# Writing out the expert loop of an attention-and-experts block, and moving weight loads, row scatters and the first two experts' work around its last heads

## The chip, the cores and the metric

One core of one Trainium2 chip. The metric is the device time of one execution in microseconds (us); lower is better. The core's engines are PE (TensorE, the matmuls), DVE (VectorE), ACT (ScalarE), POOL (GpSimd) and SP (SyncE, which here only issues DMA transfers). Each runs its own program in order and waits on semaphores.

## The reference

2048 tokens (8 sequences of 256) of width 256 are normalised; attention with 16 heads of width 16 and a mixture of 64 experts (6 per token, width 176) with a shared expert (width 352) are both applied to the normalised rows, and added to the input.

```
xn = layernorm(x)                                  # (8, 256, 256)
qkv = xn @ w_qkv.T + b_qkv                         # heads 16 x 16
attn = softmax(q @ k.T / 4) @ v  ->  @ w_o.T + b_o
scores = softmax(xn @ gate_w.T)                    # 64 experts
topk_w, topk_ids = top_k(scores, 6); topk_w /= sum(topk_w)
routed = sum over experts e of a token: topk_w * (silu(xn @ Wg_e) * (xn @ Wu_e)) @ Wd_e
shared = (silu(xn @ Sg) * (xn @ Su)) @ Sd
out = x + attn + routed + shared
```

## The kernel before, in words

Every float product is made of three matmuls on split operands (`product`, lines 660 to 662): high by high, high by low, low by high. ACT makes the high part (`..H`), DVE the low part (`..L`). So each operand of TensorE passes ACT, then DVE.

**Stages.** First layer norm, router, projections and the shared expert (up to some 128 us). Then a loop in Python over slots `n` = 0 to 140 (`SLOT_END`), one per head (`HEADS` = 128): `scores_t(n)` makes a head's scores on PE, `prob(n)` their exponentials on ACT (line 1194), `weigh(g)` weighs the values of four heads (line 763), `natural` and `norm` bring the result back, and `extra(n)` puts projections of later sequences, transposes of maxima (`mT`), and the output product of a finished sequence (`out_proj`) at fixed slots. Maxima of heads are taken 17 heads ahead; `maxima_move(hb)` moves those of eight heads by a small DMA from `mTs` into a row of `QS` (line 348), and `scores_t` of every eighth slot waits for it. Batch b's queries and keys are moved by `qk_move(b)` (line 430).

**Routing.** Each token's row (with its experts and weights, tile `XE`) is scattered by POOL into 256 rows per expert in device memory (`slot_rows`, line 595): 96 indirect DMAs. POOL also has to make the low parts `qlo` and `klo` of batches 3 to 7 (line 546), and the scatters stand between those: 8 before each `qlo`, 4 before each `klo`, the remaining 36 behind the last. When all have landed SP loads the rows of the first four experts (`load_rows`, line 376, into `xin`). The weights of an expert (352 KB `wgu`, 176 KB `wd`) are loaded by `load_w` (lines 363 and 364) into one of four buffers of `raw`.

**Experts.** For expert c: `rows_t` (transposes, line 922), `up` in two halves (352 columns, tiles `GH`, `GL`, `xTH`, `xTL`), `silu` (ACT, line 1220), `mul` (DVE, line 1628), `act_t` (line 943), `down` (256 columns, `DH`, `DL`, `aTH`, `aTL`), `weighted` (ACT, line 1249, tile `y`), and `add` (POOL, line 622): two indirect DMAs that add into `out` for even and into `sums` for odd experts. `weights_of` (DVE, line 1651) takes the expert's row numbers `ids` and weights `wcol`. `step(i, c)` overlaps expert c's up products with expert c-1's down products. Experts 0 and 1 are begun in the slots: rows of expert 0 at slot 122 (`X0_SLOT`), everything else from slot 131 (`UP0_SLOT`) on. Experts 0 to 7 and 56 to 63 are written out; those between run in a hardware loop of six turns of eight on each engine (SP and POOL: seven).

Two of the waits that the prediction speaks of, `add` on POOL counting `y_free` up at line 620 only once the add before the previous one has landed:

```
def weights_of(i, c):                       # DVE
    s = c % 4
    wait(y_free, BODY * i + c - 2)
    nc.vector.tensor_copy(ids[:, s, :], xin[:, s, :, C_TOK].bitcast(i32))
def add(i, c):                              # POOL
    pool.wait_ge(y_ok, 2 * BODY * i + (2 * c + 2))
    pool.wait_ge(added[n], 32 * (BODY // CHAINS) * i + 32 * (c // CHAINS))
    pool.sem_inc(y_free, 1)
```

## Time and profile before

| what | value |
|---|---|
| three runs | 606.83 us median (604.56 to 607.55) |
| the profiled execution | 605.47 us, span 603.8 us |
| busy in the span | PE 86%, PE weight loads 75%, DVE 74%, ACT 63%, POOL 62% |
| DMA | 120.8 MB, mean 200 GB/s |
| TensorE clock granted, mean | 0.95 of full speed |
| the chain that ended last, by engine | PE 25%, issue 20%, POOL 19%, DMA 12%, DVE 9% |

The span runs from the first to the last instruction; the execution's own time is 1.67 us longer. Busy shares are averages over stages with different limits, so the prediction reads each stage by itself. PE's clock has two levels, 0.5 (1.2 GHz) and 1.0 (2.4 GHz); a value between is a mean over a stretch that has both.

### The profile page before, as it was taken

The numbers are of one execution on the slowest core, as the hardware profiler recorded it, in microseconds if no ns is written. First come the engines' busy times: TensorE is split into PE (matmuls) and PEld (weight loads), VectorE is DVE, ScalarE is ACT, GpSimd is POOL, SyncE is SP. The second block draws the span as 40 slices with busy tenths as digits, with TensorE's granted clock in tenths as the row PEclk, the third lists the DMA queues.
The fourth block names the chain that finished last, engine by engine and source line by source line (L and its number), as shares of the span: only waits on it lengthen the run. The fifth ranks groups of instructions, "written<-read, shape, count | busy, mean of one in ns | idle before, by whom it ended". The sixth has DMA issues, their size and how long they took to land.

```text
span 603.8 us, 13462 instructions
## 1 busy us (share of the span) xinstructions
PE 520.4 (86%) x4058; PEld 455.6 (75%) x4058; DVE 447.0 (74%) x1087; ACT 382.7 (63%) x811; POOL 375.5 (62%) x314
## 2 busy tenths in 40 slices
PE   1696898799999999895789999999999999999930
PEld 1485887676667666553589999999999999999920
DVE  5876879766766776672379898988888888888810
ACT  2456212237766776475468888888888888888810
POOL 2278734552776667774047777777777776777760
PEclk9997989889999999898989999999999999999965
DMA  8899993044886687764079999999999999999637
GB/s 269 302 256 297 276 340 126 1 116 98 186 179 161 163 203 181 228 201 140 19 188 233 242 250 223 232 247 217 238 236 235 235 233 236 235 225 234 139 44 139
DMA packets 89759, 120.83 MB, mean 200 GB/s; under 512 B 13757, under 2 KB 65918, under 8 KB 89460
## 3 DMA queue, kind: packets, MB, share of 16 engines
q1 hardware_dynamic: 66404, 92.19, 54.3%
q0 software_dynamic: 23312, 28.10, 24.7%
q8 instruction: 23, 0.38, 0.3%
q14 instruction: 20, 0.16, 0.1%
HBM read 58.99 MB, written 54.79 MB: 188 GB/s over the span
## 4 chain that ended last, share of the span: by engine, by line
PE 25%; issue 20%; POOL 19%; DMA 12%; DVE 9%; SPq 6%; ACT 5%; POOLq 1%; DVEq 0%; ACTq 0%
DMA out<-y,ids 8%; PE bank L660 7%; POOL out L622 6%; POOL slot_rows L595 6%; POOL sums L622 6%; PE bank L662 5%; PE bank L661 5%; SPq L403 4%; DVE mx L1565 2%; PE bank L747 2%; ACT full L1131 2%; PE bank L763 1%; ACT EX L1194 1%; DMA QS<-qhi 1%; PE bank L731 1%
## 5 line engine op out<-in xcount | busy, mean ns | idle before, releaser
L622 POOL DMA_INDIRECT out<-y,ids x64 | 104.6, 1635 | 67.5 <-ACT y L1249 39.6
L622 POOL DMA_INDIRECT sums<-y,ids x64 | 100.9, 1576 | 32.7 <-issue 26.9
L595 POOL DMA_INDIRECT slot_rows<-XE,posi x96 | 93.3, 972 | 35.2 <-issue 35.2
L1565 DVE TENSOR_REDUCE mx<-bank 128x2 f32<-128x512 f32 x128 | 84.6, 689 | 35.7 <-PE bank L731 28.1
L1194 ACT ACTIVATE EX<-bank 128x512 f32<-128x512 f32 x128 | 72.1, 600 | 39.2 <-PE bank L747 38.5
L660 PE MATMUL bank<-GH,xTH 128*128 128x352 f32 x256 | 93.2, 364 | 0.8 <-DVE xTL L1342 0.8
L662 PE MATMUL bank<-GH,xTL 128*128 128x352 f32 x256 | 82.8, 324 | 0.0
L661 PE MATMUL bank<-GL,xTH 128*128 128x352 f32 x256 | 82.2, 321 | 0.0
L660 PE MATMUL bank<-DH,aTH 88*128 88x256 f32 x256 | 74.4, 291 | 6.2 <-DVE aTL L1342 6.0
L662 PE MATMUL bank<-DH,aTL 88*128 88x256 f32 x256 | 73.2, 286 | 0.0
L661 PE MATMUL bank<-DL,aTH 88*128 88x256 f32 x256 | 73.2, 286 | 0.0
L1342 DVE TENSOR_TENSOR GL<-raw,GH 128x704 fp32r<-128x704 f32 x64 | 57.0, 891 | 20.2 <-ACT GH L1216 20.1
L1249 ACT ACTIVATE y<-bank,wcol 128x256 f32<-128x256 f32 x128 | 53.8, 471 | 12.2 <-PE bank L662 12.1
L1220 ACT ACTIVATE sg<-bank 128x176 f32<-128x176 f32 x128 | 40.7, 318 | 30.3 <-PE bank L662 26.0
L660 PEld LDWEIGHTS bank<-DH,aTH 88*128 88x128 f32 x256 | 49.3, 193 | 9.7 <-DVE aTL L1342 5.8
L747 PE MATMUL bank<-QS,KS 49*128 49x256 f32 x256 | 49.4, 316 | 6.0 <-ACT EX L1194 3.4
L1216 ACT ACTIVATE GH<-raw 128x704 fp32r<-128x704 f32 x64 | 50.0, 782 | 0.0
L661 PEld LDWEIGHTS bank<-DL,aTH 88*128 88x128 f32 x256 | 49.7, 194 | 0.0
L662 PEld LDWEIGHTS bank<-DH,aTL 88*128 88x128 f32 x256 | 49.7, 194 | 0.0
L660 PEld LDWEIGHTS bank<-GH,xTH 128*128 128x128 f32 x256 | 48.7, 190 | 1.1 <-DVE xTL L1342 1.1
L1342 DVE TENSOR_TENSOR xTL<-bank,xTH 128x512 fp32r<-128x512 f32 x64 | 43.8, 684 | 7.7 <-ACT xTH L1233 7.5
L747 PEld LDWEIGHTS bank<-QS,KS 49*128 49x128 f32 x256 | 34.7, 191 | 19.1 <-issue 6.2
(162 smaller groups left out, 1404.7 us busy)
## 6 DMA issues: line engine op xcount, KB each, us to landing
raw<-wgu SPq DMA_DIRECT2D x64, 352.0 KB
slot_rows<-fill SPq DMA_DIRECT2D x64, 272.0 KB, 6.6
xin<-slot_rows SPq DMA_DIRECT2D x64, 272.0 KB, 4.8
raw<-wd SPq DMA_DIRECT2D x64, 176.0 KB
QS<-qhi SPq DMA_DIRECT2D x32, 128.0 KB
KS<-khi SPq DMA_DIRECT2D x32, 128.0 KB, 4.7
sums<-fill SPq DMA_DIRECT2D x9, 256.0 KB, 5.8
base<-x SPq DMA_DIRECT2D x4, 512.0 KB, 8.9
```

Source lines behind the costliest of these rows:

```text
L595: pool.indirect_dma_start(xs_d, bass.IndirectOffsetOnAxis(ap=posi[:, i:i + 1], axis=0), XE[:, i // K, :], None).then_inc(scat_in, 16)
L622: pool.indirect_dma_start(sums[n], bass.IndirectOffsetOnAxis(ap=ids[:, c % 4, j:j + 1], axis=0), y[:, c % 4, j, :], None, bounds_check=TOK ...
L660: pe.matmul(dst, lhsT=lh, rhs=rh, start=first, stop=False)
L661: pe.matmul(dst, lhsT=lh, rhs=rl, start=False, stop=False)
L662: return pe.matmul(dst, lhsT=ll, rhs=rh, start=False, stop=last)
L747: last = pe.matmul(PB[T_B[n % 2]][:, j * SEQ:(j + 1) * SEQ], lhsT=KS[b % 3][lo:lo + 3 * HD + 1, k, j * P:(j + 1) * P], rhs=QS[b % 3][lo:lo ...
L1194: nc.scalar.activation(EX[g % 2][:, n % 4, :], PB[T_B[n % 2]][:, :], ACT.Exp, scale=SCALE)\
L1216: nc.scalar.activation(GH[c % 2][:, :], raw[:, o:o + GO], ACT.Copy).then_inc(guH_ok, 1)
L1220: nc.scalar.activation(sg[:, c % 2, j, :], PB[2 * (c % 2) + j][:, 0:F], ACT.Silu)\
L1249: nc.scalar.activation(y[:, c % 4, j, :], PB[OT_B[c % 2]][:, j * D:(j + 1) * D], ACT.Copy, scale=wcol[:, c % 4, j:j + 1]).then_inc(y_ok, 1)
L1342: return nc.vector.tensor_tensor(dst, src, raw32(hi), ALU.subtract)
L1565: nc.vector.tensor_reduce(mx[:, b % 2, :, h], s_bank(n)[:, :] .rearrange("p (j n) -> p j n", j=2), AX.X, ALU.max, negate=True)\
```

## The change

- **Experts written out:** the hardware loops over experts on all five engines become straight code (they are Python loops now).
- **Row numbers and weights of eight experts:** `ids` and `wcol` get eight places instead of four, and `weights_of(c)` waits for `y_free` of four experts earlier.
- **Scatters:** 12 before the first `qlo`, 9 before each later one, 4 before each `klo`; 28 are left behind the last `klo`.
- **Weight loads:** those of experts 0 and 1 stand behind the small transfer of maxima they stood ahead of (start of round 5 of SP's loop instead of end of round 4), those of 2 and 3 behind the maxima transfer of round 6.
- **Second maxima:** `maxima_move(1)` stands ahead of batch 2's query moves instead of between them and the key moves; SP waits there until these maxima are made.
- **First two experts:** rows of experts 0 and 1 at slots 120 and 122, up products of expert 0 at 123 and 125, of expert 1 at 127 and 128, low and high parts of both `wd` at slots 125 and 126, both `act_t` at 133, both `down` at 135, each with banks of their own (`x_bank`, `at_bank`).
- **Bias tile:** `bv2` and `pick` are 128 rows high instead of 33, the added rows zero.

```diff
-    bv2 = sb("bv2", [33, D], f32r)
-    pick = sb("pick", [33, P], f32r)
+    bv2 = sb("bv2", [P, D], f32r)
+    pick = sb("pick", [P, P], f32r)
-    ids = sb("ids", [P, 4, 2], i32)
+    ids = sb("ids", [P, BODY, 2], i32)
...
-    G0_SLOT, X0_SLOT, UP0_SLOT = HEADS - 16, HEADS - 6, HEADS + 3
+    G0_SLOT, X0_SLOT = HEADS - 16, HEADS - 8
     def x_bank(i, c):
-        return PB[(S_B[1], T_B[0])[c] if isinstance(i, int) and i == 0 and c < 2 else A_B[0]]
+        return PB[(OT_B[1], OT_B[1], S_B[1])[c] if i == 0 and c < 3 else A_B[0]]
+    def at_bank(i, c):
+        return PB[(S_B[0], T_B[0])[c] if i == 0 and c < 2 else A_B[1]]
...
             for dst, parts, ready, landed in ((QS[s], (0, 1, 0), stg_q, q_in[s]), (KS[s], (2, 2, 3), stg_k, k_in[s])):
+                if b == 2 and landed is q_in[s]:
+                    maxima_move(sp, 1)
                 sp.wait_ge(ready, b + 1)
-                if landed is k_in[s] and b >= 2:
+                if b >= 3 and landed is k_in[s]:
                     maxima_move(sp, 2 * b - 3)
...
         for b in range(B + 1):
             if 2 * b + 2 < 2 * B:
                 maxima_move(sp, 2 * b + 2)
+            if b in (B - 3, B - 2):
+                for e in range(2 * (b - B + 3), 2 * (b - B + 3) + 2):
+                    load_w(sp, e, 0, e)
...
-            if b in (B // 2, B // 2 + 1):
-                for e in range(2 * b - B, 2 * b - B + 2):
-                    load_w(sp, e, 0, e)
...
-        with sp.Fori(1, E // BODY, 1) as i:
+        for i in range(1, E // BODY):
...
-        BEFORE_Q, BEFORE_K = 8, 4
+        BEFORE_Q, BEFORE_K, MORE = 9, 4, 3
+        first = 0
         for b in range(3, B):
-            first = (BEFORE_Q + BEFORE_K) * (b - 3)
-            scatter(first, BEFORE_Q)
+            before_q = BEFORE_Q + (MORE if b == 3 else 0)
+            scatter(first, before_q)
             stage_low("q", b)
...
     # TensorE, in the slots
             if n == X0_SLOT:
                 pe.wait_ge(max_ok, HEADS)
                 rows_t(0, 0)
-            elif n == UP0_SLOT:
+            elif n == X0_SLOT + 2:
+                rows_t(0, 1)
+            elif n == X0_SLOT + 3:
                 up(0, 0, 0)
-            elif n == UP0_SLOT + 1:
+            elif n == X0_SLOT + 5:
+                up(0, 0, 1)
+            elif n == HEADS - 1:
+                pe.wait_ge(exp_ok, HEADS - 1)
+                up(0, 1, 0)
+            elif n == HEADS:
                 pe.wait_ge(exp_ok, HEADS)
-                rows_t(0, 1)
...
                 up(0, 1, 1)
+            elif n == HEADS + 5:
+                act_t(0, 0)
+                act_t(0, 1)
+                rows_t(0, 2)
+            elif n == HEADS + 7:
+                pe.wait_ge(ot_ok, HEADS // 4)
+                down(0, 0)
+                down(0, 1)
...
-        pe.wait_ge(norm_ok, HEADS // 4)
-        pe.wait_ge(ot_ok, HEADS // 4)
-        pe.wait_ge(a_free, n_free)
-        act_t(0, 0)
-        rows_t(0, 2)
-        down(0, 0)
         for c in range(2, BODY):
-            step(0, c)
-        with pe.Fori(1, E // BODY - 1, 1) as i:
+            step(0, c, first=c == 2)
+        for i in range(1, E // BODY - 1):
             for c in range(BODY):
                 step(i, c)
...
     # VectorE
-            wait(y_free, BODY * i + c - 2)
-            nc.vector.tensor_copy(ids[:, s, :], xin[:, s, :, C_TOK].bitcast(i32))
+            wait(y_free, BODY * i + c + 2 - BODY)
+            nc.vector.tensor_copy(ids[:, c % BODY, :], xin[:, s, :, C_TOK].bitcast(i32))
```

**SP's queue near the end of the heads.** SP issues DMAs in this order (`mTs` are the maxima, `wgu` and `wd` an expert's weights, `base` the finished rows). Before:

```order
L430 DMA KS_90<-klo 16x4x512
L363 DMA raw<-wgu 128x704
L364 DMA raw<-wd 88x512
L363 DMA raw<-wgu 128x704
L364 DMA raw<-wd 88x512
L348 DMA QS_87<-mTs 1x4x256 x2
L455 DMA out<-base 128x2x256
L348 DMA QS_87<-mTs 1x4x256 x2
```

And now, from the same place:

```order
L437 DMA KS_90<-klo 16x4x512
L353 DMA QS_87<-mTs 1x4x256 x2
L368 DMA raw<-wgu 128x704
L369 DMA raw<-wd 88x512
L368 DMA raw<-wgu 128x704
L369 DMA raw<-wd 88x512
L465 DMA out<-base 128x2x256
L353 DMA QS_87<-mTs 1x4x256 x2
```

The four weight transfers have changed places with the two small transfers of maxima.

**POOL's queue in front of the experts.** The last rounds of scatters (`slot_rows`) and low parts, before:

```order
L595 DMA slot_rows<-XE,posi 28672x272 x8
L546 TENSOR_TENSOR qlo<-full,qhi 128x512
L595 DMA slot_rows<-XE,posi 28672x272 x4
L546 TENSOR_TENSOR klo<-full,khi 128x512
L595 DMA slot_rows<-XE,posi 28672x272 x36
L622 DMA out<-y,ids 2304x256 x2
```

And now:

```order
L604 DMA slot_rows<-XE,posi 28672x272 x9
L555 TENSOR_TENSOR qlo<-full,qhi 128x512
L604 DMA slot_rows<-XE,posi 28672x272 x4
L555 TENSOR_TENSOR klo<-full,khi 128x512
L604 DMA slot_rows<-XE,posi 28672x272 x28
L632 DMA out<-y,ids 2304x256 x2
```

Eight scatters have moved from behind the last `klo` to places ahead of it.

**TensorE from slot 120 on.** `QS,KS` are scores of heads, `EX,V` is `weigh`, `ident,OTs` is `natural`, `ident,xin` is `rows_t`, `GH,xTH` begins an up product. Before:

```order
L763 MATMUL bank<-EX_80,V 32x256 x8
L773 MATMUL bank<-ident,OTs 128x128 x2
L747 MATMUL bank<-QS_89,KS_90 128x256 x4
L922 MATMUL bank<-ident,xin 128x128 x4
L747 MATMUL bank<-QS_89,KS_90 128x256 x4
L763 MATMUL bank<-EX_79,V 32x256 x8
L773 MATMUL bank<-ident,OTs 128x128 x2
L660 MATMUL bank<-WSH,OnTH 128x256
```

And now:

```order
L773 MATMUL bank<-EX_80,V 32x256 x8
L783 MATMUL bank<-ident,OTs 128x128 x2
L934 MATMUL bank<-ident,xin 128x128 x4
L757 MATMUL bank<-QS_89,KS_90 128x256 x4
L934 MATMUL bank<-ident,xin 128x128 x4
L670 MATMUL bank<-GH_110,xTH_119 128x352
L671 MATMUL bank<-GL_112,xTH_119 128x352
L672 MATMUL bank<-GH_110,xTL_121 128x352
L670 MATMUL bank<-GH_110,xTH_119 128x352
L671 MATMUL bank<-GL_112,xTH_119 128x352
L672 MATMUL bank<-GH_110,xTL_121 128x352
L757 MATMUL bank<-QS_89,KS_90 128x256 x4
```

The first expert's transposes stand one pair of heads earlier, and the second's transposes and the first half of up product 0 now stand among the last heads.

## Rows read from the trace of the kernel before

**Rows 1.** Experts 2 to 63: busy PE, PEld, DVE, ACT, POOL; clock, DMA share, GB/s
```profile
311.80:575.40 263.60, 260.62 (x1951) 256.39 (x1950) 232.36 (x609) 223.23 (x486) 195.11 (x123) 1.00 0.94 226
```

**Rows 2.** TensorE's timeline at slot 96
```profile
249.90 0.38 PE L747 MATMUL bank<-QS,KS 49*128 49x256 f32 x1 [2.46 <-DMA QS<-mTs]
```

**Rows 3.** SP's timeline, 128 to 245 us
```profile
134.60 1.35 SPq L348 DMA_DIRECT2D QS<-mTs  x2
136.00 1.28 SPq L430 DMA_DIRECT2D KS<-khi  x2
...
240.76 0.59 SPq L363 DMA_DIRECT2D raw<-wgu  x1
...
243.75 1.35 SPq L348 DMA_DIRECT2D QS<-mTs  x2
```

**Rows 4.** The chain that ended last, 165 to 182 us: start, length
```profile
174.37 4.07 DMA QS<-mTs
```

**Rows 5.** The stretch behind slot 96's wait, same columns as rows 1
```profile
250.00:252.50 2.50, 2.50 (x24) 1.04 (x24) 1.29 (x2) 1.08 (x2) 1.89 (x3) 0.58 0.59 202
```

**Rows 6.** POOL's timeline, 145 to 281 us
```profile
146.46 1.27 POOL L546 TENSOR_TENSOR qlo<-full,qhi 128x512 fp32r<-128x512 f32 x1 [11.94 <-ACT full L1131]
...
226.22 1.28 POOL L546 TENSOR_TENSOR qlo<-full,qhi 128x512 fp32r<-128x512 f32 x1 [2.63 <-ACT full L1131]
...
233.92 0.99 POOL L595 DMA_INDIRECT slot_rows<-XE,posi  x1 [0.16 <-issue]
...
278.77 0.96 POOL L595 DMA_INDIRECT slot_rows<-XE,posi  x1 [0.30 <-issue]
```

**Rows 7.** TensorE's timeline from slot 120 to expert 2
```profile
276.02 0.38 PE L747 MATMUL bank<-QS,KS 49*128 49x256 f32 x1
...
284.01 0.45 PE L922 MATMUL bank<-ident,xin 128*128 128x128 f32 x1 [5.53 <-DMA xin<-slot_rows]
...
311.84 0.27 PE L943 MATMUL bank<-ident,act 128*88 128x128 f32 x1
```

**Rows 8.** SP's timeline, 272 to 304 us
```profile
272.42 1.19 SPq L348 DMA_DIRECT2D QS<-mTs  x2
281.21 1.92 SPq L376 DMA_DIRECT2D xin<-slot_rows  x4
...
303.36 0.35 SPq L363 DMA_DIRECT2D raw<-wgu  x1
```

**Rows 9.** From the first expert's rows on, columns as rows 1
```profile
284.00:311.80 27.80, 22.72 (x158) 18.85 (x159) 13.99 (x38) 14.25 (x28) 2.72 (x2) 0.87 0.38 104
```

**Rows 10.** DVE's timeline at the end of the slots
```profile
300.95 0.69 DVE L1708 TENSOR_TENSOR base<-bank,base 128x512 f32<-128x512 f32 x1 [1.30 <-PE bank L662]
```

**Rows 11.** TensorE's timeline in experts 22 to 24
```profile
397.99 0.27 PE L943 MATMUL bank<-ident,act 128*88 128x128 f32 x1
...
402.23 0.27 PE L943 MATMUL bank<-ident,act 128*88 128x128 f32 x1
...
405.68 0.38 PE L660 MATMUL bank<-DH,aTH 88*128 88x256 f32 x1 [0.50 <-DVE aTL L1342]
```

**Rows 12.** DVE's timeline at the same turn of the loop
```profile
403.82 0.17 DVE L1651 COPY ids<-xin 128x2 int32<-128x2 int32 x1 [0.31 <-POOLq L620]
...
404.86 0.69 DVE L1342 TENSOR_TENSOR aTL<-bank,aTH 88x512 fp32r<-88x512 f32 x1 [0.35 <-issue]
```

**Rows 13.** Waits ahead of line 1651, whole span: us, times
```profile
  POOLq L620: 7.6, 16
```

**Rows 14.** DMA queues of instructions, 311.8 to 366 us: packets, MB, share
```profile
q8 instruction: 3, 0.05, 0.4%
q14 instruction: 3, 0.02, 0.1%
```

**Rows 15.** The same stretch by engine, columns as rows 1
```profile
311.80:366.00 54.20, 54.17 (x408) 53.48 (x407) 48.77 (x129) 46.92 (x104) 38.94 (x26) 1.00 0.97 232
```

**Rows 16.** PE's longest idle among the experts
```profile
371.06 0.38 PE L660 MATMUL bank<-DH,aTH 88*128 88x256 f32 x1 [0.83 <-DVE aTL L1342]
```

More of the change, by code:

```diff
@@ L504, in _ @@
         link(pool.memset(ones[:, :], 1.0))
+        link(pool.memset(raw32(bv2[:, :]), 0.0))
+        pool.sem_inc(bv_set, 1)
         link(pool.memset(raw32(pick[:, :]), 0.0))
@@ L627, in _ @@
             add(0, c)
-        with pool.Fori(1, E // BODY, 1) as i:
+        for i in range(1, E // BODY):
             for c in range(BODY):
@@ L919, in rows_t @@
             wait(xt_ok, BODY * i + c)
+            if i == 0 and c == 3:
+                pe.wait_ge(a_free, n_free)
             for k in range(DC):
@@ L939, in act_t @@
             wait(mul_ok, 2 * BODY * i + 2 * c + 2)
-            wait(at_ok, BODY * i + c)
+            if i or c > 1:
+                wait(at_ok, BODY * i + c)
             for k in range(2):
                 for j in range(2):
-                    last = pe.transpose(PB[AT_B][0:FH, (2 * k + j) * P:(2 * k + j + 1) * P],
+                    last = pe.transpose(at_bank(i, c)[0:FH, (2 * k + j) * P:(2 * k + j + 1) * P],
                                         in_=act[:, c % 2, j, k * FH:(k + 1) * FH], identity=ident[:, :])
@@ L1094, in _ @@
         sc.wait_ge(b_in, 48)
-        nc.scalar.activation(bv2[:, :], bv[:, :], ACT.Copy).then_inc(bv_hi, 1)
+        sc.wait_ge(bv_set, 1)
+        nc.scalar.activation(bv2[0:33, :], bv[:, :], ACT.Copy).then_inc(bv_hi, 1)
         logits_t(0)
@@ L1304, in _ @@
                         .then_inc(a_hi, 1)
-        act_high(0, 0)
-        rows_high(0, 2)
         gate_high(0, 3)
-        down_high(0, 1)
-        weighted(0, 0)
         for c in range(2, BODY):
-            step(0, c)
-        with sc.Fori(1, E // BODY - 1, 1) as i:
+            step(0, c, first=c == 2)
+        for i in range(1, E // BODY - 1):
             for c in range(BODY):
@@ L1632, in act_low @@
             wait(atH_ok, BODY * i + c + 1)
-            low(aTL[c % 2][:, :, :], PB[A_B[1]][0:FH, :].rearrange("p (k n) -> p k n", k=2),
+            low(aTL[c % 2][:, :, :], at_bank(i, c)[0:FH, :].rearrange("p (k n) -> p k n", k=2),
                 aTH[c % 2][:, :, :]).then_inc(at_ok, 1)
@@ L1711, in _ @@
                     ve.sem_inc(a_free, 1)
-            if n == UP0_SLOT + 2:
-                rows_low(0, 1)
-        gate_low(0, 2)
-        down_low(0, 0)
-        weights_of(0, 1)
-        act_low(0, 0)
-        rows_low(0, 2)
         gate_low(0, 3)
-        down_low(0, 1)
-        weights_of(0, 2)
         for c in range(2, BODY):
-            step(0, c)
-        with ve.Fori(1, E // BODY - 1, 1) as i:
+            step(0, c, first=c == 2)
+        for i in range(1, E // BODY - 1):
             for c in range(BODY):
```

65 lines of the change are left out of this document (41 added, 24 removed).

## The prediction, made before the changed kernel ran

> **What bounds the kernel now.** I read by stage, not by the page's shares. The table by stretch comes first: from 311.8 to 575.4 us PE is busy 260.6 of 263.6 us at full clock, DMA 0.94, every other engine less [rows 1]. So the experts, 44% of the span, run at TensorE's pace: the transposes `act_t` of two neighbouring experts start 4.24 us apart in undisturbed steps [rows 11]. There are 61 steps from `act_t(2)` at 311.84 to `act_t(63)` at 575.4; at 4.235 they would take 258.3, they take 263.5: **5.2 us of stalls** is all that this stage can give back without a cheaper expert. Then I followed TensorE's timeline through the end of the heads, where idle time is larger. Slot 96 waits 2.46 us for the small transfer of maxima [rows 2]; slot 122 waits 5.53 us for the rows of expert 0 [rows 7]; and between 284.0 and 311.8 PE is busy 22.7 of 27.8 us at a mean clock of 0.87 [rows 9]. The sum is made against the profiled execution, 605.47 us (span 603.8 and 1.67 around it); it lies 1.4 below the median of 606.83.
>
> **1. Weight loads behind the maxima (slot 96).** Two experts' weights, 1056 KB, are issued from 240.76 on, and the maxima's two small transfers at 243.75 stand behind them [rows 3]; they let PE go only at 249.90, 5.5 us after the second was issued (at about 244.4). The one such transfer in the chain that ended last took 4.07 us [rows 4]. With that, PE goes on at 248.5 instead of 249.9: 1.4 us. After the wait the granted clock is 0.58 over 2.5 us [rows 5], half its time and more at the lower of 1.2 and 2.4 GHz; with a wait of 1.0 us instead of 2.46 I let that go: 1.4 more (0.42 of 2.5 us, and a smaller part behind it, less what would not have been PE's anyway). Taken 2.8; bounds 1.4 (the clock falls all the same) and 4.2 (the whole wait and the clock). The weights themselves come 4 to 9 us later than before, and are first wanted by `GH` of expert 0 at slot 112, some 20 us after: no cost. If they weren't in time, the price would be their landing, four to five us.
>
> **2. Scatters and rows (slots 120 to 122).** From 233.92 to 278.77 POOL issues 36 scatters behind the last `klo` with nothing else: 44.85 us for 35 spacings, 1.28 each [rows 6]. Eight fewer end 10 us earlier. The ones moved forward cost nothing where they go: four lie in the 11.94 us that POOL is idle before the first `qlo`, and one in each later round, whose idle before `qlo` was 2.63 us at the last [rows 6] against 1.28. So the scatters are done at 268.7; the row load follows 2.44 behind the last scatter's start as before (278.77 to 281.21), 271.0. In SP's queue it also stands behind the maxima of the last heads, issued 272.42 for 1.19 [rows 8], and these come 2.8 earlier by part 1: 270.8. PE took up the rows 2.8 us after SP issued them (281.21 to 284.01), so they are there at 273.8, ahead of slot 120, whose scores stood at 276.02 [rows 7] and now stand at 273.2. The 5.53 us go altogether, although the rows are now wanted a slot pair earlier.
>
> **3. From slot 120 to expert 2.** Before, 276.02 to 311.84: 35.8 us [rows 7]. It holds the wait of 5.53, 5.1 idle (27.8 less 22.7) and 0.13 of 27.8, 3.6 us, lost to the lower clock [rows 9]. Without all three 21.6 remain, a gain of 14.2 and the upper bound. The lower bound is that only the wait goes, with the clock it brought down not counted: 5.5. Between them I lay the new order out by the durations of the trace. New waits: `rows_t(0,1)` shares a bank with `rows_t(0,0)`, so PE waits there for `xTH` and `xTL` (0.6 and 0.7 us), 1.3; scores of slots 124 and 126 stand behind an up product each and ACT's exponentials of the last heads wait, 1.0; `act_t(0,1)` and `act_t(2)` wait for their `mul` without a down product in front, 0.8; and expert 4's weights. SP issues these after the last finished rows, which wait for the addition into `base` that ends at 301.64 [rows 10]; before, `wgu` went out 1.7 behind it, at 303.36 [rows 8], and expert 2 came late enough to hide their way. Now expert 2's step begins just behind that addition, `GH` of expert 4 is wanted about 2 us after the issue, and the way of two such transfers takes 4 or so (the small maxima alone 4.07 [rows 4]): 2.0 of stall, and 0.7 of lower clock after it. Sum of what is left or new: 5.8; plus 21.6 is 27.4, against 35.8: **8.4, taken 8.2**.
>
> **4. The experts.** The 5.2 us have two parts. At a turn of the loop DVE has 0.35 us of issue time in front of `aTL` that other steps don't have [rows 12], and PE then stands for `aTL`, 0.50 us at 405.68 [rows 11]. And DVE waits for `y_free` before it takes the row numbers, 16 times, 7.6 us in total [rows 13], since four places of `ids` make expert c's copy wait for the landing of the add of expert c-4. Straight code removes the first, eight places the second; ACT's own wait for `y_free` is two experts looser, some 8 us, and nothing in the trace waits on it. Straight code is no slower: experts 2 to 14, written out or in the loop's first turn, which has to be fetched too, ran 54.17 of 54.20 us busy [rows 15], with six packets of instructions fetched meanwhile [rows 14]. The page Runtime: NRT & Kernel Launch of the Trainium skill, section Instruction fetch mechanics, says that a taken branch to a page outside the fetch window forces a fetch and a stall, while straight code is fetched ahead; the trace shows the small stall. I take 4.7 of the 5.2 (a late add can still be felt at the very end); bounds 0 and 5.5.
>
> **5. Second maxima first.** SP issues them at 134.60 between queries and keys [rows 3]. Ahead of the queries it must wait for `mTs`, so the query moves of batch 2 start 4.4 us later and the key moves 3.0 later (from 136.00 [rows 3]). Behind them stand ACT's `stage("q", 3)` and the scores of head 32 on PE at about 147, while the last key move lands at about 147: cost 0.3, bounds 0 and 3.0 (the whole delay).
>
> **6. Bias rows.** One more memset of 0.2 us or so on POOL, which then idles 21 us for the norm; matmuls of the same 256 columns. Nothing.
>
> **Sum:** 2.8 + 8.2 + 4.7 - 0.3 = 15.4, so 605.47 - 15.4 = 590.1; rounded **590 us**. All terms at their low ends (1.4 + 5.5 + 0 - 3.0 = 3.9) give 601.6, all at their high ends (4.2 + 14.2 + 5.5) 581.6.
>
> **The rivals.**
> - *The adds become the bound.* With PE at 4.235 without pause, the adds of one chain must land and be followed every 8.47 us. DMA is at 0.94 to 0.97 [rows 1, 15], and `y_free` came late 16 times [rows 13]. If lateness adds up instead of being caught up, POOL falls behind until ACT stands on `y_free`, and part 4 gives nothing: 590.1 + 4.7 = 594.8. Against: POOL is busy only 195.1 of 263.6 us [rows 1], so it can catch up. Chance 0.17.
> - *The last heads stay as loose as they were.* The waits in part 3 only change their names: 8.2 becomes 5.5, and part 4 loses one us at the end: 593.8. For it: ACT and DVE get four more conversions among the exponentials, and PE's in-order queue puts whole up products ahead of scores. Chance 0.16.
> - *The hand-over packs tight.* Expert 4's weights land in time and the clock stays up: 11 to 12 in part 3, 586. Chance 0.11.
> - *Slower: straight code starves.* Six packets per 12.8 experts [rows 14] are 22.5 for the 48 experts that leave the loop. If each stopped PE as long as its longest idle among the experts, 0.83 us [rows 16], that is 18.7 us: 605.47 - 15.4 + 18.7 = 608.8. It decides from 0.68 us per packet (15.4 by 22.5). Against it speaks all of [rows 15]: six packets, 0.03 us idle. Chance 0.04.
> - *Nothing moves,* since every gain is given back at the next wait: 604. Chance 0.03.
>
> **How the numbers follow.** My forecast has what is left, 0.49, with a range of its own from 587 to 593.5. The range of all, 585 to 598, holds it and the first three rivals, and leaves out the last two and the tails of the sum, not over 2 in 10. A measurement of this kernel can't tell 0.5%, 3 us, from no change. All cases but the last two lie more than that below: faster 0.93, same 0.03, slower 0.04.
>
> **What would show it.** Right: no PE wait for maxima at slot 96 over 1.2 us; none for `xin` at slot 120; from slot 120's scores to expert 2's `act_t` some 27 us; steps of experts at 4.23 to 4.25 with no idle of PE over 0.3; no wait of DVE ahead of line `ids`; no idle of ACT ahead of `y` for POOL. Wrong: a PE or ACT wait for `raw` of expert 4 well over 2 us, clock under 0.9 between 270 and 305, PE gaps wherever instruction packets are fetched, or POOL behind `y` by more than 4 us at the end.

## The result and the profile after

The changed kernel took 599.09 us (median of 4 runs, 596.80 to 599.89), the kernel before 606.78 (median of 4): ratio 0.986, 95% interval 0.982 to 0.990. It is faster, as forecast, but the gain is 7.7 us instead of 15.4, and 599.1 lies above the range. Timed twice more beside the experiments, it took 595.12 (ratio 0.985 [0.977, 0.992]) and 597.41 (0.980 [0.977, 0.983]). So one set of rounds places it within 2 us or so, and the shortfall against 590 is 5 to 9 us. (The ratios leave out each kernel's runs over 1.5% above its fastest; where a kernel scatters more than that, they stand nearer to 1 than the medians.)

The profiled executions are 605.47 and 598.9 us long, the spans 603.8 and 597.3. I cut both spans at instructions that exist in both. "Last wait of the first stage" is PE's idle of 2.4 us ahead of a matmul with `WSH`; "scores before slot 120" are those with a wait of 0.68 for ACT's exponentials.

| from, to | before, us | after, us | gain | forecast |
|---|---|---|---|---|
| start, last wait of the first stage (117.42; 116.44) | 117.4 | 116.4 | 1.0 | 0 |
| to the scores before slot 120 (272.20; 268.88) | 154.8 | 152.4 | 2.3 | 2.5 (parts 1, 5) |
| to `act_t(3)` (316.08; 306.33) | 43.9 | 37.5 | 6.4 | 8.2 (part 3) |
| to `act_t(63)` (575.37; 561.61) | 259.3 | 255.3 | 4.0 | 4.7 (part 4) |
| to the end of the span | 28.5 | 35.7 | **-7.2** | 0 |

The first row is chance: nothing of weight was changed there, and over the twenty profiles of this document that place lies anywhere from 115.0 to 119.4. The last row has the answer: at `act_t(63)` the changed kernel is 13.8 us ahead, and about half of that is lost behind it, where PE has nothing left to do. TensorE's timeline after, at the places of [rows 2, 7]:

```profile
145.94 0.66 PE L741 MATMUL bank<-KS,QS 48*128 48x256 f32 x2 [2.08 <-issue]
...
219.29 0.38 PE L757 MATMUL bank<-QS,KS 49*128 49x256 f32 x1 [1.19 <-DMA QS<-mTs]
...
248.18 0.35 PE L757 MATMUL bank<-QS,KS 49*128 49x256 f32 x1 [0.54 <-ACT EX L1211]
...
272.70 0.64 PE L757 MATMUL bank<-QS,KS 49*128 49x256 f32 x4
...
275.41 0.63 PE L934 MATMUL bank<-ident,xin 128*128 128x128 f32 x4 [0.70 <-DMA xin<-slot_rows]
...
298.91 0.64 PE L956 MATMUL bank<-ident,act 128*88 128x128 f32 x4 [0.78 <-DVE act L1650]
...
301.90 0.66 PE L934 MATMUL bank<-ident,xin 128*128 128x128 f32 x4 [1.39 <-DMA xin<-slot_rows]
...
304.79 0.39 PE L670 MATMUL bank<-DH,aTH 88*128 88x256 f32 x1 [1.26 <-DVE aTL L1364]
...
306.33 0.60 PE L956 MATMUL bank<-ident,act 128*88 128x128 f32 x4
...
561.61 0.60 PE L956 MATMUL bank<-ident,act 128*88 128x128 f32 x4
```

The 2.46 us at slot 96 are 0.54 and for another reason (248.18); the 5.53 us for expert 0's rows are 0.70 (275.41). New are a wait at 145.94, for the key moves of batch 2 (the line names no releaser, but the last of these moves landed at 145.85), and two around 302, for expert 4's rows and weights. By stretch, with the columns of [rows 1], experts 3 to 63 and what follows:

```profile
306.30:561.60 255.30, 254.51 (x1918) 251.62 (x1917) 228.97 (x599) 218.49 (x477) 193.17 (x116) 1.00 0.95 231
561.60:597.30 35.70, 2.31 (x18) 1.84 (x16) 0.98 (x2) 2.16 (x5) 15.09 (x10) 0.56 0.57 86
```

PE is now idle 0.8 of 255.3 us. The last 35.7 us are POOL's and the DMA engines'; some 16 of them are the merge of `sums` into `out` behind the last add, which the kernel before has as well. ACT's last `y` and POOL's timeline after it, of the changed kernel:

```profile
565.71 0.84 ACT L1266 ACTIVATE y<-bank,wcol 128x256 f32<-128x256 f32 x2 [2.51 <-PE bank L672]
```
```profile
567.37 1.56 POOL L632 DMA_INDIRECT sums<-y,ids  x1 [0.30 <-DMA out<-y,ids]
569.23 1.56 POOL L632 DMA_INDIRECT sums<-y,ids  x1 [0.30 <-issue]
571.10 1.56 POOL L632 DMA_INDIRECT out<-y,ids  x1 [0.30 <-DMA sums<-y,ids]
572.96 1.56 POOL L632 DMA_INDIRECT out<-y,ids  x1 [0.30 <-issue]
574.83 1.56 POOL L632 DMA_INDIRECT sums<-y,ids  x1 [0.30 <-issue]
576.69 1.56 POOL L632 DMA_INDIRECT sums<-y,ids  x1 [0.30 <-issue]
581.02 0.99 POOL L645 DMA_DIRECT2D out<-sums  x1 [2.77 <-DMA sums<-y,ids]
```

and the same place of the kernel before:

```profile
580.31 0.84 ACT L1249 ACTIVATE y<-bank,wcol 128x256 f32<-128x256 f32 x2 [3.43 <-PE bank L662]
```
```profile
582.02 1.56 POOL L622 DMA_INDIRECT sums<-y,ids  x1 [1.26 <-ACT y L1249]
583.88 1.56 POOL L622 DMA_INDIRECT sums<-y,ids  x1 [0.30 <-issue]
587.99 0.99 POOL L635 DMA_DIRECT2D out<-sums  x1 [2.54 <-DMA sums<-y,ids]
```

Before, the last expert's first add starts 0.9 us behind its `y` (580.31 + 0.84 to 582.02), and POOL had waited for ACT. After, it starts 8.3 us behind (566.55 to 574.83), and POOL issues six adds back to back, 1.87 apart. I call this distance the **lag**. Before it is 0.8 to 1.4 at every fourth expert; after it is 0.9 from expert 4 to 12, 3.8 at 24, 9.4 at 40, 8.1 at 52. The page's chain that ended last says the same in one line (before: PE 25%, issue 20%, POOL 19%, DMA 12%):

```profile
DMA 40%; PE 17%; POOL 11%; issue 8%; DVE 8%; SPq 8%; ACT 5%; POOLq 0%; DVEq 0%; ACTq 0%
```

Why POOL falls behind shows where it waits for its own chain, that is for the last add into the same buffer. POOL's timeline after, experts 11 to 13 (odd experts add into `sums`, even ones into `out`):

```profile
346.47 1.56 POOL L632 DMA_INDIRECT sums<-y,ids  x1 [0.95 <-DMA sums<-y,ids]
348.33 1.56 POOL L632 DMA_INDIRECT sums<-y,ids  x1 [0.30 <-issue]
350.55 1.56 POOL L632 DMA_INDIRECT out<-y,ids  x1 [0.65 <-issue]
352.41 1.56 POOL L632 DMA_INDIRECT out<-y,ids  x1 [0.30 <-issue]
355.22 1.56 POOL L632 DMA_INDIRECT sums<-y,ids  x1 [1.26 <-DMA sums<-y,ids]
```

From one add of a chain to the next are 8.75 us: 1.86 to the second instruction, 1.56 for it, and 5.33 until its landing lets POOL go on (349.89 to 355.22). TensorE leaves two experts' time, 8.47, of which 5.05 for the landing. The five such waits that the views name in this profile give 4.8 to 6.1, median 5.2. With the loads over, at the very end, the same wait takes 2.77.

These five are the late landings only, and the view is short of waits: from expert 18 on it names the chain at the second instruction of an expert, or not at all. The trace also has the time of every landing. From the end of the second instruction to the landing it took 2.7 to 5.7 us in experts 4 to 54, median 4.0, and where POOL stood for it, it went on 0.83 us later. That is a round of 8.2 for the median, 0.2 under TensorE's 8.47, and over it for 19 of 51. In experts 4 to 56 the chain held 35 of 53 experts' first adds, against 11 in the kernel before, where the median landing was 3.3. So the chain is late by single landings, with a median that just fits, and the question is why POOL doesn't catch up between them; its own four instructions take 7.4 of the 8.47.

The answer stands in the instructions of 2.05 us. Here is the kernel of the last but one experiment below (`fifth_load_sooner`) at experts 24 and 25, a stretch in which it stays 3.8 us behind; POOL, then DVE, which makes the low parts of weights from two tiles in SBUF (`raw`, `GH` and `raw`, `DH`):

```profile
399.45 2.06 POOL L633 DMA_INDIRECT out<-y,ids  x1 [0.30 <-issue]
401.82 1.56 POOL L633 DMA_INDIRECT out<-y,ids  x1 [0.30 <-DMA sums<-y,ids]
403.68 2.05 POOL L633 DMA_INDIRECT sums<-y,ids  x1 [0.30 <-issue]
```
```profile
399.40 0.68 DVE L1365 TENSOR_TENSOR DL<-raw,DH 88x512 fp32r<-88x512 f32 x1
...
403.62 0.68 DVE L1365 TENSOR_TENSOR DL<-raw,DH 88x512 fp32r<-88x512 f32 x1
```

An add that begins while DVE is in such an instruction ends 1.43 to 1.46 us behind that instruction's end, and so lasts up to 2.1 us instead of 1.56. In the twenty profiles 593 adds behind expert 3 began inside one with over 0.2 us of it to come, and 573 lasted longer than 1.63 us; the other 20 had begun within 0.05 us of its start. Of the 585 adds that lasted longer than 1.63 us, 580 end in that way. At a distance of 3.8 us behind `y` the first add of every expert meets it: the pair then takes 2.05 + 0.30 + 1.56 + 0.30 = 4.21 us, one step of TensorE, and POOL can't gain on it. The same place comes again one step later, at 8.1. That adds are held is shown by these rows; that it is what keeps the lag at its levels is my reading of them, as no experiment took DVE's instructions away.

### The profile page after: what moved, and what is told of

Its sections match the earlier page's. It is cut to its first block, busy times and chain, and to the rows that moved or that the text cites. A ratio compares the mean times of both kernels' runs of the same rounds, so it can differ in the third digit from the quotient of the medians.

```text
span 597.3 us, 12401 instructions
## 1 busy us (share of the span) xinstructions
PE 508.7 (85%) x4058; PEld 448.5 (75%) x4058; DVE 447.3 (75%) x1087; ACT 381.0 (64%) x811; POOL 383.9 (64%) x315
## 4 chain that ended last, share of the span: by engine, by line
DMA 40%; PE 17%; POOL 11%; issue 8%; DVE 8%; SPq 8%; ACT 5%; POOLq 0%; DVEq 0%; ACTq 0%
DMA sums<-y,ids 19%; DMA out<-y,ids 18%; PE bank L670 4%; POOL slot_rows L604 4%; SPq L408 4%; PE bank L672 3%; PE bank L671 3%; POOL out L632 3%; POOL sums L632 3%; PE bank L757 2%; SPq L437 2%; ACT full L1148 2%; DVE mx L1587 2%; ACT EX L1211 1%; DMA QS<-mTs 1%
## 5 line engine op out<-in xcount | busy, mean ns | idle before, releaser
L632 POOL DMA_INDIRECT out<-y,ids x64 | 107.2, 1675 | 62.6 <-DMA out<-base 29.4
L632 POOL DMA_INDIRECT sums<-y,ids x64 | 106.0, 1656 | 32.3 <-issue 19.5
L1211 ACT ACTIVATE EX<-bank 128x512 f32<-128x512 f32 x128 | 72.2, 601 | 35.7 <-PE bank L757 35.0
L741 PE MATMUL bank<-KS,QS 48*128 48x256 f32 x256 | 47.9, 313 | 3.1 <-issue 2.1
L671 PEld LDWEIGHTS bank<-GL,xTH 128*128 128x128 f32 x256 | 48.6, 190 | 0.0
```

Of the source, the lines that this page charges most:

```text
L632: pool.indirect_dma_start(sums[n], bass.IndirectOffsetOnAxis(ap=ids[:, c % BODY, j:j + 1], axis=0), y[:, c % 4, j, :], None, bounds_check= ...
L671: pe.matmul(dst, lhsT=lh, rhs=rl, start=False, stop=False)
L741: last = pe.matmul(s_bank(n)[:, j * SEQ:(j + 1) * SEQ], lhsT=QS[b % 3][lo:lo + 3 * HD, k, j * P:(j + 1) * P], rhs=KS[b % 3][lo:lo + 3 * HD ...
L1211: nc.scalar.activation(EX[g % 2][:, n % 4, :], PB[T_B[n % 2]][:, :], ACT.Exp, scale=SCALE)\
```

## The experiments

The expectations speak of theories by letter. A: a chain's landing sets the adds' pace. B: eight places let the lag grow. C: fetched instructions delay the landings. D: the DMA engines' throughput is the bound. E: the early second maxima cost time ahead of slot 120.

**The adds (theory A): a chain's landing is the bound, and four places or eight only decide who waits for it.** First the same kernel with a third chain:

> The changed kernel with the adds of the experts on three chains in turn instead of two; the third goes to a region that is neither set to zero nor merged, so the output lacks the contributions of every third expert, and everything else, bytes per expert too, is the same. Each chain then has 12.7 us per add instead of 8.5. Theory A (an add waits for its chain's last landing): POOL follows y within 2 us at every expert, the last add starts 6 us or more sooner, total 590 to 593. Theory D (the DMA engines' throughput is the bound, and the chain only shows it): the adds are issued in time but land late; loads of weights and rows come late instead, or the last landings do, total 596 to 599.

```diff
-    CHAINS = 2
+    CHAINS, FILLED = 3, 2
...
-            n = c % CHAINS
+            n = (BODY * i + c) % CHAINS
...
-                pool.wait_ge(added[n], 32 * (BODY // CHAINS) * i + 32 * (c // CHAINS))
+                pool.wait_ge(added[n], 32 * ((BODY * i + c) // CHAINS))
```

593.20 us (ratio 0.978 [0.972, 0.984]), 5.9 below the changed kernel's first timing and 1.9 to 5.9 below its three. Lag 0.9 to 1.4 from expert 4 on, 0.9 at the last; `act_t(3)` to `act_t(63)` 253.8. No add stood for its chain, though the landings were no shorter (median 4.3 from experts 4 to 54). Theory D falls by the time, the lag and the end (28.3 us behind `act_t(63)`). The rates don't decide it: the DMA engines moved 239 to 241 GB/s between 366 and 546 us, against 237 to 238 in the first profile of the changed kernel and 240 to 242 in the two later ones. This kernel shows a cause and is no remedy: it leaves out a third buffer's zeroing and merge.

> The changed kernel with ids and wcol in four places again, so that DVE's copy of expert c's row numbers waits for the landing of the add of expert c-4, as before the change. The adds ran 8.3 us behind y at the last expert of the changed kernel (0.9 in the kernel before), and 7.3 us of its gain were lost behind the last act_t. Theory A (an add of a chain has to land before the next one, and these landings, with the DMA engines full, set the pace; the lag is there whatever holds PE): the wait comes back on DVE, PE pays some of it at once, the lag at expert 63 is smaller by as much, the total is the same within 1.5 us (598 to 600). Theory B (eight places are what lets the lag grow, since nobody holds the loads back any more): the lag stays under 3 us, the last add starts 4 us or more earlier, 594 to 596.

```diff
...
-            wait(y_free, BODY * i + c + 2 - BODY)
-            nc.vector.tensor_copy(ids[:, c % BODY, :], xin[:, s, :, C_TOK].bitcast(i32))
+            wait(y_free, BODY * i + c - 2)
+            nc.vector.tensor_copy(ids[:, s, :], xin[:, s, :, C_TOK].bitcast(i32))
...
```

607.72 us (1.000 [0.995, 1.006]): theory A had the place right and the size wrong, theory B the lag right and the time wrong. The lag at the last expert is 0.9 again, but PE needs 264.65 us from `act_t(3)` to `act_t(63)`. All gain of the head start is gone. The view of waits of this run, 311 to 560 us (us in total, times, longest), has the place:

```profile
DVE ids L1673 <- POOLq L630: 15.7, 28, 1.3
...
POOL sums L632 <- DMA sums<-y,ids: 9.5, 8, 1.6
```

With eight places the first of these lines is absent. The same in the old order:

> The kernel before, with only ids and wcol in eight places; loops and the order up to expert 2 stay. DVE's 16 waits for y_free (7.6 us) are gone. The prediction's part 4, its greater share: PE gains 2 to 3 us over the experts, and the total as much, 603 to 605. Theory A: PE gains that, but the adds lag by 3 to 5 us at the last expert as in the changed kernel with loops (4.6), since no wait holds the experts to the pace of the chain any more; the total stays within 1.5 us of before, 605.5 to 608.

604.70 us (0.997 [0.994, 1.000]), 2.1 below before. PE gains 2.4 over the same 60 experts (256.85), the lag at the last is 4.6 and the end 2.8 longer: the prediction holds for the gain, theory A for the lag. Of the totals the prediction's (603 to 605) was met and theory A's (605.5 to 608) missed by 0.8.

**The loops (theory C): fetched instructions delay the landings.**

> The changed kernel with the experts in loops of eight again on all five engines; eight places stay. Theory C (the written-out experts fetch instructions, 33 and 30 packets and 0.79 MB against 0.4 or so, over DMA engines that are already at 0.97 to 1.00, and this makes the adds land later): no packets of instructions between 372 and 540 us, the lag of the adds at expert 63 under 5 us, total 594 to 597. Theory A (chain landings set the pace with or without them): the lag at the end 7 to 9 us less the 2 us that PE loses at the turns, total 598 to 600. The prediction's own step (loop turns cost PE 2 to 3 us of stalls) gives 600 to 602.

```diff
...
-        for i in range(1, E // BODY - 1):
+        with pe.Fori(1, E // BODY - 1, 1) as i:
...
```

The same line is changed for each of the five engines.

595.65 us (0.983 [0.976, 0.991]), lag 4.6 at the last expert. That looked like a hit, so it was timed again in the rounds of the changed kernel:

> The changed kernel once more, beside the loops, so that the two are timed on one chip in the same rounds. If the loops' gain of 3.4 us between calls is the kernel's and not the chip's, this one is 598 to 600 and stands 3 to 4 us above the kernel with loops.

> The changed kernel with the experts in loops of eight, a second time. Theory C: 595 to 597, lag of the adds at the last expert 4 to 6 us. If the first result was chance, the same as the changed kernel within 1 us.

595.12 for the changed kernel, 599.46 for the loops (0.986 [0.979, 0.994]). The order is reversed, though not clear of noise, since the intervals of the two ratios overlap; theory C falls for eight places. The profiles say more than the times: this execution of the changed kernel had a lag of 4.5 at the last expert instead of 8.3, and between `act_t(63)` and the end 31.7 us instead of 35.7. A third one (597.41, below) had 4.0 and 31.5. **The lag has two levels in one and the same kernel**: 3.3 to 5.2 us at the last expert in ten of the twelve profiles of kernels with eight places and two chains, 7.9 and 8.3 in the other two. PE's 60 experts took 253.3 in this run against 255.3, so the higher level cost PE 2 us as well.

The loops' own price shows in PE's part. The 60 experts take 255.8 to 257.3 us in the six profiles of looped kernels with eight places, and 253.3 to 254.4 in the four of written-out kernels at the lower level. At each turn, experts 15, 23, 31, 39 and 47, the looped ones have a step of 4.5 us or more instead of 4.24, and the written-out ones have not. Writing out is worth 2 to 3 us there, as part 4 said.

> The changed kernel with loops, and every second expert of the loop one more transfer of 16 KB from DRAM to DRAM in one packet (28 in all, 0.46 MB), which nothing waits for before the end: the packets of fetched instructions without written-out code (it had 10 of 16 KB and 9 of 8 KB more than the loops). Theory C (a long packet holds up one of the 16 engines, and with it the landing of an add that has nothing to spare): lag of the adds at the last expert 7 us or more, total 598 to 601. If fetched packets aren't the reason, but something else in written-out code: 595 to 597, lag 4 to 6 us.

```diff
...
+                if c % 2 == 0:
+                    sp.dma_start(spare_to[bass.ds(BODY // 2 * i + c // 2, 1), :],
+                                 wgu[0:1, :, :].rearrange("a p n -> a (p n)")[:, 0:4093]).then_inc(spare_in, 16)
...
```

599.72 us against 599.46 for the loops in the same rounds; lag 3.7. The time lies in theory C's span, but so does the kernel without packets: no effect. Then the same question with four places:

> The kernel before, with only its experts written out on all five engines instead of looped over eight; four places of ids and the whole order up to expert 2 stay. The prediction's part 4: the turns of the loop cost PE 2 to 3 us, so 603 to 605. Theory C (fetched instructions delay the landings of the adds, and with four places DVE, and through it PE, stands behind every late landing; the changed kernel with four places had 28 waits of DVE for y_free, 15.7 us, and 264.65 us from act_t(3) to act_t(63)): the same steps take 263 to 266 us instead of 259.3, total 610 to 614, slower than before.

611.87 us, median of ten runs from 603.6 to 618.9 (before in those rounds 606.80), but ratio 1.000 [0.995, 1.005]. Its profile, of a run of 613.98 that the ratio leaves out, has 266.37 us for the 60 experts and 28 waits of DVE for `y_free`, 16.8 us, at a clock of 1.00. The ratio shows no difference within 3 us either way, so neither forecast is borne out, and the 266.37 is of one long execution and proves nothing about the kernel.

> The changed kernel with loops and with ids in four places: what is left of the change are the scatters, the first weights, the second maxima and the slots around the last heads. Fourth corner of written out or looped by four or eight places; the others are 607.7 (written out, four), 599.1 (written out, eight), 595.7 (loops, eight). Theory C with A (late landings are paid at once with four places and at the end with eight, and fetched packets make more of them): from act_t(3) to act_t(63) some 259 us as in the kernel before, lag 0.9, total 597 to 599, since the end comes 9 to 10 us sooner than before by the head start alone. If four places cost 8 us whatever the code, as in written-out code: 603 to 605.

602.12 us (0.995 [0.990, 0.999]), 262.46 for the 60 experts, 18 waits of DVE of 11.1 us, lag 0.9. Neither alternative: four places cost 2.7 against the loops in the same rounds, not 8. Then the packets again, where nobody has slack:

> The changed kernel with loops and four places, and for every second expert of the loop one packet of 16 KB from DRAM to DRAM (28 in all). If long packets delay the landings of adds, and four places make PE pay at once: act_t(3) to act_t(63) 265 us or more, DVE's waits for y_free over 14 us, total 3 to 6 us above the same kernel without them, 605 to 608. If it is something else in written-out code (its fetch in the instruction queues themselves, or other instruction timing): within 1 us of the kernel beside it.

> The changed kernel with loops and four places, a second time, beside the one with packets: 600 to 603, act_t(3) to act_t(63) 262 us, DVE's waits for y_free about 11 us.

603.02 with and 603.50 without packets (263.98 and 263.94 us for the 60 experts). Transfers of that size added to SP's queue cost nothing here either. Two things stay open. The changed kernel with four places took 607.7 written out (ratio 1.000) and 602.1 and 603.5 looped (0.995 and 0.990) in other rounds; only 0.7 to 2.2 us of that stand in the 60 experts (264.65 against 263.94 and 262.46), and fetched instructions go another way than these packets. And the looped kernels with four places need 262.5 to 264.0 us for experts that took 259.3 in the kernel before, with the same loops and places.

**The second maxima (theory E).**

> The changed kernel with the second group's maxima moved between the queries and the keys of batch 2, as before the change. The changed kernel had a PE wait of 2.08 us at 145.94 for the key moves of batch 2 and waits of 0.7 and 1.2 for maxima at 198 and 219 that the kernel before has not. Theory E (the early maxima cost that, 2 to 4 us): these waits go, slot 120's scores start 2 to 4 us earlier, total 595 to 597. Rival (the head start is lost at the rows, which wait for the scatters, or at the adds): 598 to 600 although the waits at 146 to 219 are gone.

```diff
-                if b == 2 and landed is q_in[s]:
-                    maxima_move(sp, 1)
...
-                if b >= 3 and landed is k_in[s]:
+                if landed is k_in[s] and b >= 2:
```

595.23 us (0.979 [0.973, 0.986]). Repeated in the rounds of the changed kernel:

> The changed kernel with the second group's maxima between queries and keys again. Over the profiles so far the way from the last wait of the first stage (PE idle 2.4 at about 117) to the 0.68 us wait of the scores at about 269 takes 152.2 to 156.0 us with the maxima first and 150.2 to 152.4 with them back. Theory E: 2 to 3 us below the changed kernel of the same call, and that way under 152.5 again. Rival: the difference is scatter, and the medians are within 1 us.

> The changed kernel, beside the three that follow. It gave 599.1 and 595.1 in two calls, so 595 to 599; lag of the adds at the last expert either near 4.5 or near 8.3 us, with 1.5 to 4 us of the total between the two.

595.01 (0.976 [0.972, 0.981]) against 597.41 (0.980 [0.977, 0.983]): 2.4 us, with overlapping intervals. The profiles are clearer than the times, since the way from the last wait of the first stage to the scores before slot 120 holds neither the start nor the adds. The six profiles with the maxima back give 149.9 to 152.9 us, mean 151.2. Eleven with the maxima first give 152.2 to 156.0, mean 154.5. The three of kernels in the old order, with two experts' weights ahead of slot 96's maxima, 154.1 to 156.0, mean 155.0. So the rest of the change gains 3.8 here, 3.6 of it between the scores of slots 90 and 102, where part 1 has its place (13.3 us in all seventeen profiles of the new order, 16.0 to 17.8 in the three of the old); and the maxima first cost 3.4.

The place of that cost shows too. With the maxima first the last key move of batch 2 lands 29.4 to 32.5 us behind the wait from which the way is counted, in the other nine profiles 26.0 to 28.0, and PE's wait near 146, 1.8 to 3.8 us, is in all eleven and in none of the nine. The waits of 0.7 and 1.2 near 198 and 219, which theory E also blamed, stay, the first in all six profiles and the second in four, so they were no part of it. And the early maxima did give something: with them back PE waits 1.2 to 3.3 us for the second maxima near 138.

> The changed kernel with two of its parts undone: the experts in loops of eight again, and the second group's maxima between the queries and keys of batch 2. Each alone gave 595.7 and 595.2 against 599.1. If the two are independent (one takes 3.4 us off the lag of the adds, the other 2 to 3.9 off the way to slot 120), 591 to 593. If the maxima's gain was the scatter of the runs, 595 to 596.

596.89 us (0.983 [0.975, 0.990]). No second gain on top of the maxima's. None was due: the loops' first gain was the level of the lag, and their turns cost PE 2 to 3 us.

**Both suspects away.**

> The changed kernel without either suspected loss: the adds on three chains in turn (the third neither zeroed nor merged, so every third expert's share is missing from the output) and the second maxima back. If lag and maxima are all that the forecast lacked: steps from act_t(3) to act_t(63) in 254 us, lag 0.9, total 588 to 591. If something else is missing: 593 or more. If the two causes share one gain: 592 to 593, as with the third chain alone.

588.40 us (0.968 [0.964, 0.973]), 9.0 below the changed kernel of the same rounds and 6.6 below the one with the maxima back, inside the forecast's own range. By stretch, and POOL's end:

```profile
303.05:557.00 253.95, 253.95 (x1919) 251.70 (x1918) 229.65 (x599) 218.99 (x477) 202.64 (x120) 1.00 0.96 234
```
```profile
563.50 1.56 POOL L630 DMA_INDIRECT out<-y,ids  x1 [1.08 <-ACT y L1264]
565.36 1.56 POOL L630 DMA_INDIRECT out<-y,ids  x1 [0.30 <-issue]
569.26 0.99 POOL L643 DMA_DIRECT2D out<-sums  x1 [2.34 <-DMA out<-y,ids]
```

PE is busy all of 253.95 us, POOL waits for ACT again, and from `act_t(63)` to the end it is 28.4 us as before the change. The output lacks every third expert's share here too.

**A better kernel.** The two waits around 302 us stand behind SP's queue: expert 4's loads are issued behind the store of the last finished rows, which waits for the addition into `base`.

> The changed kernel with the second maxima back and, in SP's queue, the loads of the fifth expert's weights and rows (number 4) ahead of the store of the last finished rows, so that they don't wait for the addition into base. The waits of PE for its rows (1.4 us at 302) and for aTL behind ACT's wait for its weights (1.2 us at 305) go: act_t(3) comes 2.0 to 2.7 us sooner after slot 120 than beside it. If the adds then follow, total 2 us below the kernel with the maxima back alone, 591 to 594; if the adds are the bound by then (the first add waits for that same store, now later), no gain: within 1 us of it.

```diff
...
+            if b == B:
+                load_w(sp, 4, 0, None)
+                load_rows(sp, 4, 0, None)
             if b >= 1:
                 sp.wait_ge(base_ok, b)
...
-        for c in range(4, BODY):
+        for c in range(5, BODY):
```

591.97 us (0.972 [0.969, 0.976]): 3.0 below the kernel with the maxima back, 5.4 below the changed one, and the fastest with the whole computation. From the scores before slot 120 to `act_t(3)` it takes 33.9 us instead of 37.2 beside it, 3.3 sooner and a little more than expected. SP's loads for expert 4, issued at 296.86 in the changed kernel, the store that they were behind, and PE:

```profile
283.59 0.40 SPq L368 DMA_DIRECT2D raw<-wgu  x1
284.04 0.40 SPq L369 DMA_DIRECT2D raw<-wd  x1
284.54 0.38 SPq L381 DMA_DIRECT2D xin<-slot_rows  x1
293.22 0.39 SPq L466 DMA_DIRECT2D out<-base  x1
```
```profile
295.76 0.64 PE L957 MATMUL bank<-ident,act 128*88 128x128 f32 x4 [0.78 <-DVE act L1651]
...
297.19 0.60 PE L935 MATMUL bank<-ident,xin 128*128 128x128 f32 x4
...
300.55 0.60 PE L957 MATMUL bank<-ident,act 128*88 128x128 f32 x4
```

From expert 2's `act_t` to expert 3's are 4.79 us instead of 7.42 (298.91 to 306.33). Its lag at the last expert is 3.8, so the last loss is still in it.

One more kernel tried to shorten the landings, on top of the one with loops and maxima back:

> As the kernel with loops and maxima back, and xin takes slots 2p and 2p+1 of an expert in partition p instead of p and p+128, so a row load has 128 packets of 2176 bytes instead of 256 of 1088. Bytes are the same; the order of an expert's rows changes, not the sums. If packets cost the DMA engines time beside their bytes, the DMA share between 366 and 546 us falls from 0.97 to 0.93 or less, landings of the adds are shorter, the lag at the last expert falls from 4.6 to under 2, total 588 to 590. If bytes alone count, share, lag and time are those of the kernel beside it within 1 us.

```diff
-        sp.dma_start(xin[:, c % 4, :, :], src.rearrange("(j p) n -> p j n", p=P)).then_inc(r_in[c % 4], 16)
+        sp.dma_start(xin[:, c % 4, :, :], src.rearrange("(p j) n -> p j n", p=P)).then_inc(r_in[c % 4], 16)
```

597.54 us (0.985 [0.977, 0.993]), DMA share 0.93 to 0.96 against 0.95 to 0.99 beside it, lag 3.3 instead of 5.2, time 0.7 above. Fewer packets take a little work off the engines and do not shorten the landings (median 4.2 from experts 4 to 54, against 3.8 beside it).

## Why the prediction was wrong, step by step

- **Part 4 failed, and with it the weighing of the rival "the adds become the bound".** The stalls went as said (4.0 of 4.7 in the first profile, 6.0 and 5.8 in the other two), and no wait of DVE for `y_free` is left. But "a late add can still be felt at the very end" was priced at half a microsecond and is worth 7.2 in the first profile, 3.2 and 3.0 in the others. With the end counted, part 4 gave -3.2, 2.8 and 2.9 instead of 4.7, once below its lower bound of 0. The rival was right in its mechanism and put the price at the wrong end: POOL "falls behind until ACT stands on `y_free`" happened (4 such waits of ACT, 1.7 us, in the first profile, where PE took 2 us longer than in the other two), but most of the debt was paid after the last expert.
- **The wrong quantity.** The argument against that rival was that POOL is busy only 195 of 263.6 us and can catch up. What counts is a chain's round: 1.86 + 1.56, the landing, and 0.83 until POOL goes on. With the changed kernel's median landing of 4.0 that is 8.2 to 8.3 against 8.47, and each landing over 4.2 makes the chain late. And by the rows above POOL does not catch up where DVE's instructions hold its adds. The trace of before has only a warning of this: the eight waits for a chain that its views name come with 4.6 to 5.7 us, but its median landing is 3.3, and the longer landings came with the change (3.9 with eight places alone). The waits of DVE that I counted as a stall to be removed kept the adds in step: with four places the lag at the last expert is 0.9 in all six profiles, with eight and two chains 3.3 or more in all twelve.
- **Part 5 was mis-sized.** 0.3 taken, 3.4 by the profiles and 2.4 by the times. The key moves start 1.8 us later against the last wait of the first stage (forecast 3.0), but their last landing comes 4.4 later, and PE stood at 145.94 for exactly these moves, 2.08 us there and up to 3.8 in other profiles. The forecast put their landing and the scores of head 32 at the same 147 and priced the difference at nearly nothing. That the upper bound of 3.0 is near is luck.
- **Part 1** was about right: 2.8 forecast; 3.6 between slots 90 and 102. Slot 96 waits 0.54. Its upper bound, the whole wait of 2.46 and the clock's 1.4, is 3.9 and not 4.2.
- **Part 2** right but for 0.70 us: the last scatter starts at 269.13 (forecast 268.7) and the rows are issued at 272.27 (forecast 271.0, of which it took the earlier 270.8), wanted at 274.7.
- **Part 3** right in sum up to expert 2, and late by one step. From slot 120's scores to `act_t(2)` are 26.2 us (272.70 to 298.91), forecast 27.4, before 35.8. The stall for expert 4's weights was forecast ahead of `act_t(2)` at 2.0 and came behind it at 3.2 (7.42 us from `act_t(2)` to `act_t(3)`, 4.24 before). Net 6.4 instead of 8.2.
- **Straight code does not starve PE:** right with eight places (254.51 us busy of 255.30, with 11 and 11 packets of instructions fetched between 372 and 540 us). The kernel before fetched none in that stretch and had four turns of its loop there, so the small stall at a turn, which part 4 sets beside a rule on fetches, is here no fetch. With four places nothing is shown either way.
- **The sum.** With the lag and the early maxima both away the kernel takes 588.4, so no loss as large as these two was missing from 590.1. That it comes so near is in part luck: in its profile part 3 gives 6.9 instead of 8.2, the stretch with part 1 3.7 instead of 2.8, the experts 5.4 instead of 4.7, and the first stage 2.4 by chance.

## What to carry to other kernels

Before you remove a wait, ask what it kept in step: waits of 7.6 us in total can be the regulator of a queue that has no slack. For a queue of dependent transfers compute the round, from issue through landing to the next issue, with the landing times read under load, all of them and not only those that someone waited for, and compare it with the time the producers leave; a median that just fits is not enough if nothing lets the queue catch up. Busy shares say nothing about it. Read the stretch behind the last instruction of the bounding engine as a stage of its own, because a debt of an engine off the path is paid there. And when a kernel scatters by 1%, judge a step by cutting the profiles at common instructions rather than by one median: that separated the maxima's 3.4 us and the loops' 2 to 3, and showed the loops' first gain of 3.4 to be the level of the lag.

## What the runs showed of the hardware

- An indirect accumulating transfer of 128 rows of 1 KB landed 1.9 to 6.0 us after the end of its issuing instruction while loads kept the DMA engines at 0.92 to 0.99 (medians of the profiles 3.3 to 4.3), and POOL went on 0.83 us after a landing that it stood for. Once the loads had stopped, that wait was 2.3 to 2.8 in all.
- An issuing instruction of POOL took 1.56 us, and up to 2.1 when it began inside a DVE instruction that subtracts one SBUF tile from another (`GL`, `DL`): 580 of the 585 that lasted over 1.63 us end 1.43 to 1.46 us behind the end of such an instruction.
- The distance of the adds behind `y` settles at levels near 0.9, 4 or 8 us rather than growing evenly, and which of the upper two is reached differs between executions of one kernel. The levels lie one expert's step of 4.24 us apart, as DVE's instructions do. Above 8.5 ACT stands for `y_free`, as it may be only two experts ahead; the largest distance from expert 2 on in any profile is 10.4.
- A turn of the hardware loops made one step of PE 4.5 us or more instead of 4.24, with no packet of instructions fetched in the kernel before.
